# Graph layer on one core: SyncE's fetches of staged chunks interleaved 40 to 31 with its spills

### What is the reference?

```python
x = h @ W
el = x @ Wl.T
er = x @ Wr.T
e = jnp.exp(jax.nn.leaky_relu(el[src] + er[dst], negative_slope=0.2))
rowsum = jax.ops.segment_sum(e, src, num_segments=N)
w = e / jnp.maximum(rowsum, EPS)[src]
heads = [jax.ops.segment_sum(w[:, hd:hd + 1] * x[dst], src, num_segments=N) for hd in range(H)]
out = jax.nn.elu(jnp.stack(heads, axis=1) + b)
```

### Which lines change?

The constant `AHEAD` is replaced by a list that names, for each fetch, the step of SP's loop that it stands in.

```diff
-    STAGE, STAGES, AHEAD = 8, 3, 10
+    STAGE, STAGES = 8, 3
...
+    FETCH_AT = [10 + n if n < 4 else 14 + (n - 3) * 31 // 40 for n in range(NST)]
...
-            for n in range(NST + AHEAD):
+            for n in range(max(NST, FETCH_AT[-1] + 1)):
                 if n < NST:
                     spill(n)
                 if n == 3:
                     left_terms()
-                if n >= AHEAD:
-                    fetch(n - AHEAD)
+                for q in range(NST):
+                    if FETCH_AT[q] == n:
+                        fetch(q)
             landed(NST - 1)
```

### What did one profiled run look like?

The page is one execution under the profiler, slowest core; times in us unless marked ns, Lnnn a source line. Parts: engine busy times, 40 slices in busy tenths (PEclk is TensorE's granted clock), DMA queues, the critical chain, the costliest instruction groups (busy, mean ns, idle before and its releaser), DMA issues.

```text
span 2986.6 us, 48066 instructions
## 1 busy us (share of the span) xinstructions
PE 1888.2 (63%) x8550; PEld 1584.1 (53%) x8551; DVE 2065.1 (69%) x4596; ACT 1868.2 (63%) x6576; POOL 1825.2 (61%) x1826
## 2 busy tenths in 40 slices
PE   1763365157676667888887665655656562478993
PEld 0331332046566666777776555555555552367772
DVE  8988688866677667888887666665655656844453
ACT  1443343177678778999998666666666664654541
POOL 0004788877777777437777777777777750444453
PEclk8786677555555555555555555555555555589996
DMA  9011211133323332111111111111111115234664
GB/s 322 8 12 33 52 41 30 45 100 89 89 74 89 89 87 77 53 35 28 28 29 28 28 29 28 28 28 28 29 28 29 28 22 144 85 116 155 191 200 135
DMA packets 159838, 206.71 MB, mean 69 GB/s; under 512 B 47107, under 2 KB 117051, under 8 KB 159490
## 3 DMA queue, kind: packets, MB, share of 16 engines
q0 software_dynamic: 60992, 82.75, 12.8%
q1 hardware_dynamic: 91408, 115.05, 11.8%
q10 hardware_dynamic: 7346, 7.92, 0.9%
HBM read 124.08 MB, written 74.97 MB: 67 GB/s over the span
## 4 chain that ended last, share of the span: by engine, by line
POOL 52%; issue 18%; PE 12%; DVE 8%; ACT 7%; DMA 2%; ACTq 1%; SPq 0%; POOLq 0%; DVEq 0%
POOL arena L1665 51%; PE ps L1310 4%; PE ps L1326 3%; DVE arena L699 2%; DVE arena L700 2%; ACT arena L1496 1%; PE ps L1131 1%; ACT arena L1485 1%; PE ps L1318 1%; PE ps L1302 1%; ACT arena L1474 1%; ACT ps L1475 1%; PE ps L1234 1%; POOL arena L1688 1%; PE ps L1262 1%
## 5 line engine op out<-in xcount | busy, mean ns | idle before, releaser
L1665 POOL DMA_INDIRECT arena<-gather_table,arena x1612 | 1620.9, 1006 | 821.2 <-issue 488.0
L1234 PE MATMUL ps<-arena 128*128 x4784 | 1097.4, 421 | 387.8 <-DVE big L888 382.4
L1234 PEld LDWEIGHTS ps<-arena 128*128 128x128 f32 x4784 | 1042.8, 330 | 454.2 <-issue 453.9
L864 DVE TENSOR_TENSOR ps<-ps,arena 128x512 f32<-128x512 f32 x598 | 388.0, 694 | 388.6 <-ACT arena L1491 323.6
L1496 ACT ACTIVATE arena<-lane,arena 128x32 f32<-128x32 f32 x2392 | 536.4, 311 | 0.0
L1485 ACT ACTIVATE arena<-arena 128x2 f32 x1196 | 254.3, 286 | 418.4 <-SPq L1774 251.5
L877 DVE TENSOR_TENSOR arena<-ps,arena 128x1024 f32<-128x1024 f32 x299 | 365.9, 1224 | 117.7 <-ACT ps L1475 117.6
L872 DVE TENSOR_TENSOR ps<-ps,arena 128x1024 f32<-128x1024 f32 x299 | 367.6, 1229 | 36.3 <-ACT arena L1496 35.9
L1224 PE MATMUL ps<-el,pick_w 48*128 x1196 | 204.6, 294 | 221.2 <-issue 166.6
L1474 ACT ACTIVATE arena<-ps 128x1024 f32<-128x1024 f32 x299 | 302.4, 1011 | 62.1 <-issue 61.4
L1475 ACT ACTIVATE ps<-ps 128x1024 f32<-128x1024 f32 x299 | 302.7, 1012 | 0.0
(11 more groups left out here) (292 smaller groups left out, 1898.5 us busy)
## 6 DMA issues: line engine op xcount, KB each, us to landing
arena<-gather_table,arena POOLq DMA_INDIRECT x1612, 2.4
staged_rows<-arena SPq DMA_DIRECT2D x40, 552.0 KB, 2.8
arena<-staged_rows SPq DMA_DIRECT2D x40, 552.0 KB, 5.1
arena<-slot_rows SPq DMA_DIRECT2D x119, 128.0 KB, 2.2
expert_rows<-arena SPq DMA_DIRECT2D x119, 128.0 KB, 2.7
slot_rows<-ends_w SPq DMA_DIRECT2D x2, 4480.0 KB, 25.5
arena<-big SPq DMA_DIRECT2D x112, 56.9 KB
slot_rows<-ends_w SPq DMA_DIRECT2D x1, 6272.0 KB, 33.1
```

The source lines that it names most:

```text
L864: ins = dve.tensor_tensor(z5[:, :, c, :, :], row, bcast(er[:, :, c, :], 3, WN), ALU.add)
L1234: ins = pe.matmul(ps[:, 6 + u % 2, i * AW:i * AW + AW], share_w[u % 4][:, (i * GT + c) * P:(i * GT + c + 1) * P], gat[:, bass.ds(place["ag ...
L1665: pool.indirect_dma_start(rows, None, table_d, bass.IndirectOffsetOnAxis(ap=dst_x[:, t:t + 1], axis=0)).then_inc(s_gat[p % LAND], 16)
```

### What were the times without the change?

| | |
|---|---|
| median of 3 runs | 2994.3 us (2986.27 to 2997.49) |
| the profiled execution's own time | 2988.45 us |
| its span on the core | 2986.6 us |
| POOL busy | 1825.2 us, 61% |
| DVE busy | 2065.1 us, 69% |
| ACT busy | 1868.2 us, 63% |
| PE busy, PEld busy | 1888.2 us (63%), 1584.1 us (53%) |

### What was predicted before the run?

GpSimd's gathers were taken to set the end, with one stand waiting for SP to free a ring place. From 2991.6 us, less 71.6 for that stand and 0 for the other terms, came 2920 us, range 2908 to 2942.

### What happened to the run time?

Run time went down by 2.5%.

The changed kernel takes **2919.14 us** (median of 4 runs, 2911.13 to 2922.26) against 2992.23 (4 runs, 2986.27 to 2997.49) of the kernel before: a ratio of 0.9752, 95% interval 0.9724 to 0.978. The forecast was 2920.0. The profiled execution took 2922.26 us.

The account below looks back on a forecast made before the run.

Parts of the forecast that it names:

- The stand removed (71.6 us): GpSimd's wait at pair 352 for SP to free a ring place goes whole: 71.89 less 0.30, 71.6 us saved.
- Transfers: Spills and fetches run closer together, 9.4 in place of 7.9 us per 20 us; contention stays hidden, taken at 0.
- Gathers beside a busier VectorE: GpSimd's gathers keep 941 to 952 ns although VectorE gets denser in the group loop, taken at 0.
- The third rival: GpSimd's gathers slow beside the denser VectorE, 2.03 in place of 1.25 us each: 3193 us, chance 0.02.
- Fetches ahead of spills: On SP, fetches 8 to 35 waiting ahead of spills delay neither the last spill nor pair 320, taken at 0.
- the chunk time of 15.77 us: Unhindered consumer's time per chunk, from fetches 31 to 39 behind the last spill in the kernel before.
- the 7.7 that were to spare: Margin on SP: fetch 35 expected at 1147.5, spill 39 due at 1155.26, so 7.7 us to spare.
- the way from ScalarE's chunk to the fetch: Lag of SP's fetch behind ScalarE's chunk, for groups in flight between ScalarE and the addition: 21.6 us.
- The first rival: Consumer some per cent slower beside spills, fetch 35 holds up spill 39: 2929 us at 16.4, 2944 at 17.0; chance 0.07.
- The order of fetch 39: SP issues the last fetch at about 1210.6 instead of 1303.73; expected between 1200 and 1225.
- The second and fourth rival: Second: fetches on SP become bound, 3025 us, chance 0.02; fourth: nothing moves, end hangs on consumer, 2992 us, chance 0.03.

Follow-up runs that it names:

- 36 spills: Changed order, masked waits, but a sparser feed of 40 fetches for 36 spills instead of 31: 2957.55 us, ratio 0.9885 to the kernel before.
- 28 spills: Changed order, masked waits, but a denser feed of 40 fetches for 28 spills instead of 31: 2966.93 us, ratio 0.9912 to the kernel before.
- 28 spills, wait put off: Feed of 40 fetches for 28 spills, with GpSimd's wait for the spills moved from pair 320 to pair 333: 2931.51 us, ratio 0.981.
- wait put off, first run: Masked changed kernel (40 fetches for 31 spills) with GpSimd's wait for the spills at pair 333 instead of 320: 2913.19 us, ratio 0.9743.
- wait put off, second run: The masked changed kernel with GpSimd's wait for the spills at pair 333 measured again, five runs: 2909.29 us, ratio 0.9729.
- the one with the added activation: Masked changed kernel plus one more 128x8 ScalarE activation per group, its result unused: 2918.79 us, ratio 0.9767 to the kernel before.
- the second control: Changed kernel with only the table values of three waits masked, no value changed, measured a second time: 2919.44 us, ratio 0.9769.
- the controls: Two measurements of the changed kernel with only three waits' table values masked: 2925.52 us (ratio 0.977) and 2919.44 us (0.9769).
- the added VectorE operation: Masked changed kernel plus one more 128x256 VectorE operation per group, its result unused: 2920.67 us, ratio 0.9755 to the kernel before.

### Why was the prediction right?

**The stand removed (71.6 us): right.** It went whole. In the two profiled executions the last gather comes 68.1 us earlier: 71.6 for the stand, less 5.4 because pair 320 starts at 1164.44 and not 1159.08, plus 1.8 because the 971 steps from there to the last gather take 1212.1 us, and before, without the stand, 1214.0. What follows the last gather is 1.8 us longer (543.8 against 542.0), which makes the span's 66.2. The medians lie 73.1 apart. That the median came within 0.9 us of the forecast is in part luck, since the runs of the changed kernel alone spread over 11 us.

**The 5.4 us are hardly a cost of the new order.** Spill 39 is issued 3.15 us after the last gather of its chunk starts (1157.74); before it was 2.6. So the order held the spill up by at most 0.6 us. The rest came earlier: by 600 us, before the first moved fetch, 193 gathers had started here and 197 in the execution before. One formula accounts for the traces: the start of the last gather before 600 us, plus the gathers left at 1.248 us, plus the stands (each less the usual gap of 0.30).

| kernel | gathers by 600 us, the last at | stands after, us | formula | last gather |
|---|---|---|---|---|
| before | 197, 598.8 | 76.7 | 2441.5 | 2444.64 |
| changed | 193, 599.7 | 5.5 | 2376.1 | 2376.58 |
| 36 spills | 194, 599.8 | 42.8 | 2412.3 | 2412.62 |
| 28 spills | 190, 598.8 | 53.0 | 2426.5 | 2426.91 |
| 28 spills, wait put off | 196, 599.2 | 19.1 | 2385.5 | 2385.96 |
| wait put off, first run | 196, 599.7 | 0 | 2366.9 | 2367.53 |
| wait put off, second run | 187, 599.9 | 0 | 2378.3 | 2378.64 |

It misses by 0.3 to 0.7 us in the rows with a changed order and by 3.1 in the kernel before, whose steps are 1.250 us (2.8 us more over 1415 gathers). In the other traces it misses by 0.4 to 0.8, and by 2.3 in the one with the added activation. To within that, the stands are all that the orders change, and what the gathers have done by 600 us, which none of the orders touches, is what executions differ by.

**Transfers (taken at 0): right to about 1 us.** The forecast saw that a gather's later landing is hidden for 8 pairs; it overlooked that it is not at the last chunk, where spill 39 waits for the landing and pair 320 for the spill. With 40 fetches for 31 spills, fetch 35 is issued within 1 us of the last gather of chunk 39. In the second control that gather landed 3.4 us after its start, in the kernel before 2.4. Spill 39 follows the gather's start after 3.15 us in the changed kernel and 3.54 and 3.57 in the controls, against 2.57 in the kernel before and 2.56 with 36 spills, where no fetch is near. That the fetch makes this difference is likely from these traces and was not tried by itself.

**Gathers beside a busier VectorE (taken at 0): right.** Line 1667 (1665 before) from 660 to 1149 us in the changed kernel; columns: least/median/most ns, first and last start:

```profile
L1667 POOL DMA_INDIRECT arena<-gather_table,arena x393: 940/944/957, 659.6 to 1149.0; - x197
```

393 gathers, none over 957 ns, nearly as in the earlier trace rows. The third rival falls. The Trainium skill (SBUF — State Buffer, Who interferes with whom) says that a VectorE operation with at most one input from SBUF, outside its two-port modes, doesn't contend with GpSimd; the trace agrees, since the loop's four have one such input each.

**Fetches ahead of spills (taken at 0): right, but the margin was mis-sized.** The mis-sized term is the chunk time of 15.77 us. Line 879 in the changed kernel, 720 to 1200 us:

```profile
L879 DVE TENSOR_TENSOR arena<-ps,arena x96: 1214/1226/1227, 722.2 to 1195.6; 128x1024 f32<-128x1024 f32 x96
```

95 steps in 473.4 us are 4.983 us per group, and by 3.22 groups 16.04 us per chunk, 1.7% more than the 15.77 taken from behind the last spill. Over 26 chunks that is 7.0 us, all but the 7.7 that were to spare. The trace is kinder: fetch 35 comes at 1156.83, and spill 39, 2.6 us behind the last gather of its chunk, was due at 1160.3. So 3.5 us were left, of which SP needs 0.7 between two issues, and 4.2 of the 7.7 eaten. The difference between 4.2 and 7.0 has no row of its own; it would follow if the way from ScalarE's chunk to the fetch, put at 21.6 us, were 18.2 here (fetch 35 comes 435.2 us behind fetch 7, and 26 chunks at 16.04 are 417.0). The first rival had its direction right and at 16.04 us not the size to matter: it begins to cost at 15.77 + 7.7 / 26 = 16.07. By the forecast's own sum the 0 held by 0.7 us, and that is luck.

**The order of fetch 39: right.** 1220.73, within 1200 to 1225; of the 10.1 us over the forecast's 1210.6, 5.7 are the later start of the whole (fetch 7 at 721.58, before 715.88), and the other 4.4 are near what the slower chunks add (30 x 0.27 = 8.1) less the 3.4 by which the way behind ScalarE came out shorter.

**The second and fourth rival** fall too: the consumer keeps 16.04 us beside spills, far from the 18.8 at which the fetches would be the bound, and ScalarE's 265.5 us of later waits show the end still hanging on GpSimd.

**What stays open.** What a consumer slower by some per cent costs was not shown: the added VectorE operation made spill 39 stand behind fetch 35, for 0.7 us, and beyond that only the denser feed (28 spills) did.

### What carries over to other kernels?

Where one queue serves a producer and a consumer by a written order, find each engine's unhindered rate from a stretch of the trace in which nothing holds it, and interleave in that ratio: 36, 31 and 28 spills to 40 fetches gave stands of 42.8, 5.5 and 53.0 us, so a spill too many cost 7.5 us and a spill too few 16, in the mean of each side. Before such a ratio is trusted, count the time to spare at the one step on which everything waits; and move that wait to the first instruction that really touches the memory, which here was 13 pairs later and worth more room than the whole margin.

### What did the runs show of the hardware?

**The consumer is slower beside spills and fetches.** VectorE's waits before line 879 for ScalarE's exponential (line 1477) in the changed kernel, from 720 to 1150 us and from 1230 to 1450:

```profile
DVE arena L879 <- ACT ps L1477: 17.5, 59, 0.9
```

```profile
DVE arena L879 <- ACT ps L1477: 6.4, 23, 0.3
```

59 in 86 groups against 23 in 46, 0.3 us each: 0.20 us per group against 0.14. From start to start of line 879 a group takes 4.99 us against 4.88, so these waits are about half of the difference. ScalarE, TensorE and VectorE read their items' numbers from a table at each turn of four groups; these reads in the same two stretches (columns: least/median/most ns):

```profile
L511 PEldq TENSOR_LOAD <-wide_w x66: 1101/1112/2286, 720.9 to 1142.6; - x66
L511 ACTq TENSOR_LOAD <-wide_w x44: 1004/1022/2104, 723.8 to 1143.2; - x44
L511 DVEq TENSOR_LOAD <-wide_w x22: 1099/1104/1681, 724.2 to 1142.5; - x22
```

```profile
L511 PEldq TENSOR_LOAD <-wide_w x33: 1101/1107/1117, 1238.1 to 1436.1; - x33
L511 ACTq TENSOR_LOAD <-wide_w x22: 1003/1017/1037, 1240.6 to 1437.1; - x22
```

Most take the same time in both, about 1.0 to 1.1 us, but beside spills, fetches and gathers single ones take up to 2.29 us, and behind the spills and fetches, with the gathers still running, none over 1.12. The breaks at a turn are longer as well: 0.98 against 0.70 us on ScalarE, 2.6 against 1.8 on TensorE. That the transfers slow the reads is likely from this and was not tried.

**One program differs by some 11 us with itself.** Line 1668 up to 600 us in the two executions with the wait put off:

```profile
L1668 POOL DMA_INDIRECT arena<-gather_table,arena x196: 940/946/10275, 258.5 to 599.7; - x196
```

```profile
L1668 POOL DMA_INDIRECT arena<-gather_table,arena x187: 940/944/10272, 259.7 to 599.9; - x187
```

196 and 187 gathers, 9 x 1.25 = 11.3 us, and the last gathers lie 11.1 apart. In this stretch VectorE sorts, and single gathers take up to 10.28 us, as in the earlier trace rows. From 250 to 600 us the 196 gathers kept GpSimd busy for 282.1 us and the 187 for 283.6: they were longer, 1.52 us in place of 1.44 in the mean. Over all fourteen traces 187 to 198 gathers start before 600 us, up to 14 us of gathers, which is as much as the runs of one kernel spread. That it goes by how many gathers meet the sort's operations is likely; why it changes was not tried.
